# Five semaphores in turn for POOL's indirect DMAs, and keys transposed ahead of their payload in a bitonic sort

## The diff under test

Before, the gathers of `x` took two semaphores in turn (`x_in`), the scatters two (`rows_out`), the second layer's gathers two (`l_in`), and the puts one (`put_out`). After, all gathers share five semaphores in turn by chunk (`gathered`) and all scatters and puts five (`scattered`), and POOL waits for the chunk five back. In the sort, the keys' transposes are started as soon as the keys are compared, the payload's transposes follow with a semaphore of their own, and go to another PSUM bank; the first compare after a turn reads one half of the keys from PSUM itself and copies the other half only. A compare's payload swap ("end") comes behind the next flip.

```diff
+LANES = 5
+def lane_chunks(k):
+    return len(range(k, CHUNKS, LANES))
+def x_landed(n):
+    return GATHERED * (n // LANES + 1)
+def l_landed(n):
+    return GATHERED * lane_chunks(n % LANES) + 2 * GATHERED * (n // LANES + 1)
...
+    for kind, arg in stages:
+        if kind == "flip":
+            plan.append(("flip", arg, half, 0))
+            steps += len(flips_of(arg))
+        elif kind == "turn":
+            pending.append(steps)
+            turned += 1
+        else:
+            after_turn = bool(pending)
+            end_compare()
+            plan.append(("begin", arg, half, turned if after_turn else 0))
+            copies.append((steps, half, turned if after_turn else 0))
+            steps += 4 if after_turn else 3
+            half, open_compare = 1 - half, arg
+    end_compare()
...
+        turned_keys, turned_pay = psX[:, 0:SORT_COLS], psR[:, 0, 0:SORT_COLS]
...
-        x_in = [sem("x_in0"), sem("x_in1")]
+        gathered = [sem(f"gathered{k}") for k in range(LANES)]
-        rows_out = [sem("rows_out0"), sem("rows_out1")]
+        scattered = [sem(f"scattered{k}") for k in range(LANES)]
-        l_in = [sem("l_in0"), sem("l_in1")]
...
             for n in range(1, CHUNKS):
-                if n >= 2:
-                    pool.wait_ge(x_in[n % 2], GATHERED * (n // 2))
+                if n >= LANES:
+                    pool.wait_ge(gathered[n % LANES], x_landed(n - LANES))
                 for c in range(n * GROUP, (n + 1) * GROUP):
-                    gather_x(c, x_in[n % 2])
+                    gather_x(c, gathered[n % LANES])
...
-                if n >= 2:
-                    pool.wait_ge(rows_out[n % 2], GATHERED * (n // 2))
+                if n >= LANES:
+                    pool.wait_ge(scattered[n % LANES], GATHERED * (n // LANES))
...
-            for b in range(2):
-                pool.wait_ge(rows_out[b], GATHERED * CHUNKS // 2)
+            for k in range(LANES):
+                pool.wait_ge(scattered[k], GATHERED * lane_chunks(k))
...
-            def sort_turn(i, steps_done, turned):
-                steps, half = SORT_TURNS[i]
-                pe.wait_ge(steps_done, steps)
-                for what, data in enumerate((skey, spay)):
+            def sort_turn(i, steps_done, keys_done, pay_done):
+                key_steps, pay_steps, half = SORT_TURNS[i]
+                for steps, data, to, done in ((key_steps, skey, turned_keys, keys_done),
+                                              (pay_steps, spay, turned_pay, pay_done)):
+                    pe.wait_ge(steps_done, steps)
                     for k in range(2):
-                        turn = pe.transpose(psX[:, (2 * what + k) * P:(2 * what + k + 1) * P],
-                                            data[:, half, k * P:(k + 1) * P], ident[:])
-                turn.then_inc(turned, 1)
+                        turn = pe.transpose(to[:, k * P:(k + 1) * P], data[:, half, k * P:(k + 1) * P], ident[:])
+                    turn.then_inc(done, 1)
...
-                    elif kind == "take":
-                        dve.wait_ge(sort_turned, count)
-                        so.link(dve.tensor_copy(key, psX[:, 0:SORT_COLS]))
...
+                elif kind == "begin":
+                    ka, kb = halves(key, arg)
+                    if count:
+                        dve.wait_ge(keys_done, count)
+                        ka, turned_b = halves(turned_keys, arg)
+                        so.link(dve.tensor_copy(kb, turned_b))
+                    else:
+                        dve.wait_ge(so.s, so.keyed)
+                    ko, kp = halves(skey[:, 1 - half], arg)
+                    so.do(TT(swaps[half].rearrange("p (m d) -> p m d", d=arg), ka, kb, ALU.is_gt))
+                    so.masked = so.n
+                    so.do(TT(ko, ka, kb, ALU.min))
+                    so.do(TT(kp, ka, kb, ALU.max))
+                    so.keyed = so.n
```

More of the change, by code:

```diff
@@ L64 @@
 ADDS = (HALF - 1) // UPPER
-TURN_SLOTS = 1
 EARLY_SLOTS = 14
@@ L76, in sort_plan, with end_compare @@
     col_bits = SORT_COLS.bit_length() - 1
-    plan, steps, half, turns, copies = [], 4, 0, [], []
+    stages = []
     for k in range(1, SORT_BITS + 1):
[L79 to L90, removed]
-        if k > col_bits:
[L93 to L98, removed]
+        stages.append(("flip", k))
+        if k > col_bits:
+            stages.append(("turn", None))
+            stages += [("compare", 1 << (j - col_bits)) for j in range(k - 1, col_bits - 1, -1)]
+            stages.append(("turn", None))
+        stages += [("compare", 1 << j) for j in range(min(k, col_bits) - 1, -1, -1)]
+    plan, turns, copies, steps, half, turned, open_compare = [], [], [], 4, 0, 0, None
+    pending = []
+    def end_compare():
+        nonlocal steps, open_compare
+        if open_compare is not None:
+            plan.append(("end", open_compare, 1 - half, len(copies)))
+            steps += 1
+            open_compare = None
+        for key_steps in pending:
+            turns.append((key_steps, steps, half))
+        pending.clear()
+    for kind, arg in stages:
[13 more added lines that the diff above has]
+    end_compare()
     return plan, steps, half, turns, copies
@@ L117 @@
 SORT_PLAN, SORT_STEPS, SORT_END, SORT_TURNS, SORT_COPIES = sort_plan()
-def sort_slots():
[L124 to L140, removed]
-            slots.append([])
[L142 to L149, removed]
+def lane_chunks(k):
[4 more added lines that the diff above has]
+    return GATHERED * lane_chunks(n % LANES) + 2 * GATHERED * (n // LANES + 1)
+def sort_slots():
+    slots, begun = [[]], []
+    for step in SORT_PLAN:
+        slots[-1].append(step)
+        if step[0] == "begin":
+            begun.append(len(slots) - 1)
+            slots.append([])
+    return slots, begun
+SORT_SLOTS, COMPARE_SLOTS = sort_slots()
+while SORT_SLOTS[EARLY_SLOTS][0][0] != "begin":
+    SORT_SLOTS[EARLY_SLOTS - 1].append(SORT_SLOTS[EARLY_SLOTS].pop(0))
+assert not any(step[0] == "begin" and step[3] for slot in SORT_SLOTS[:EARLY_SLOTS] for step in slot)
 def graph_layers(nc, x, src, dst, attr, ew, w1, b1, w2, b2, w, fcw, fcb, bias, eye, posn, flips, out):
@@ L369, in graph_layers @@
         r_pay_copied, pay_copied = sem("r_pay_copied"), sem("pay_copied")
-        r_sort_turned, sort_turned = sem("r_sort_turned"), sem("sort_turned")
+        r_keys_turned, keys_turned = sem("r_keys_turned"), sem("keys_turned")
+        r_pay_turned, pay_turned = sem("r_pay_turned"), sem("pay_turned")
         r_sorting, r_built, r_stored, r_order_in, r_indexed, r_staged, r_unpacked = map(
@@ L416, in graph_layers @@
                   "joint_mixed", "fixed"))
-        end_row_in, end_state_in, put_out = map(sem, ("end_row_in", "end_state_in", "put_out"))
+        end_row_in, end_state_in = map(sem, ("end_row_in", "end_state_in"))
         last_rows = (P - 1) * COLS
@@ L575, in _ @@
             sp.wait_ge(carry_out[0], DMA)
-            for b in range(2):
-                sp.wait_ge(rows_out[b], GATHERED * CHUNKS // 2)
+            for k in range(LANES):
+                sp.wait_ge(scattered[k], GATHERED * lane_chunks(k))
             fill_load(0)
@@ L585, in _ @@
                 sp.wait_ge(state_out[b], DMA * CHUNKS // 2)
-            sp.wait_ge(put_out, GATHERED * CHUNKS)
+            for k in range(LANES):
+                sp.wait_ge(scattered[k], 2 * GATHERED * lane_chunks(k))
             sp.wait_ge(carry_out[1], DMA)
@@ L611, in _ @@
             for c in range(GROUP):
-                gather_x(c, x_in[0], src_i)
+                gather_x(c, gathered[0], src_i)
             pool.wait_ge(flagged, 1)
@@ L664, in _ @@
                     pool.indirect_dma_start(halves1, bass.IndirectOffsetOnAxis(ap=idx_dst[:, c:c + 1], axis=0),
-                                            rows[:, c], None).then_inc(rows_out[n % 2], DMA)
-            for b in range(2):
-                pool.wait_ge(rows_out[b], GATHERED * CHUNKS // 2)
+                                            rows[:, c], None).then_inc(scattered[n % LANES], DMA)
+            for k in range(LANES):
+                pool.wait_ge(scattered[k], GATHERED * lane_chunks(k))
             pool.wait_ge(carry_out[0], DMA)
@@ L679, in gather_l @@
                                                 bass.IndirectOffsetOnAxis(ap=idx[:, c:c + 1], axis=0)
-                                                ).then_inc(l_in[b], DMA)
+                                                ).then_inc(gathered[n % LANES], DMA)
             def put_rows(n):
@@ L687, in put_rows @@
                                             rows[:, c], None, bounds_check=bound, oob_is_err=False
-                                            ).then_inc(put_out, DMA)
+                                            ).then_inc(scattered[n % LANES], DMA)
             pool.wait_ge(idx_ready, 3)
@@ L713, in _, with copy_payload @@
         def _(act):
-            def copy_payload(k, steps_done, copied_to):
```

(71 more changed lines are left out.)

## The computation

```python
def reference(x, src, dst, edge_attr_3, edge_weight, w1, b1, w2, b2, w, fc_w, fc_b, bias):
    h = jnp.maximum(_layernorm(x, axis=-1), 0.0)
    # layer 0: R = relu(d @ w1 + b1) @ w2 + b2, Y = spherical_harmonics(rel_vec), Fj = h[src]
    #          msg = sum of NORM * einsum("euv,ef,evi,ofi->euo", R, Y, Fj, C)
    #          x = x + zeros.at[dst].add(msg)
    x = x + _L0_gnn_ref(h, edge_weight, edge_attr_3, edge_index, w1, b1, w2, b2)
    h = jnp.maximum(_layernorm(x, axis=-1), 0.0)
    # layer 1: hp = h @ w (4 heads), e = leaky_relu(a_src[src] + a_dst[dst] + fc_b)
    #          att = softmax of e over the edges of one src
    #          x = x + mean over heads of segment_sum(att * hp[dst], src) + bias
    x = x + _L1_gnn_ref(h, edge_index, w, fc_w, fc_b, bias)
    return x
```

## Where the time went without the edit

| what | value |
|---|---|
| time, median of 3 runs | 1263.53 us (1263.34 to 1264.37) |
| the profiled execution's own time | 1266.9 us |
| its span | 1265.1 us, 10544 instructions |
| POOL busy | 947.2 us (75%) |
| DVE busy | 830.3 us (66%) |
| PE busy | 535.3 us (42%) |
| ACT busy | 413.2 us (33%) |

### Profiler output for the unedited kernel

The page is one execution under the profiler, slowest core; times in us unless marked ns, Lnnn a source line. Parts: engine busy times, 40 slices in busy tenths (PEclk is TensorE's granted clock), DMA queues, the critical chain, the costliest instruction groups (busy, mean ns, idle before and its releaser), DMA issues.

```text
span 1265.1 us, 10544 instructions
## 1 busy us (share of the span) xinstructions
PE 535.3 (42%) x2732; PEld 451.2 (36%) x2732; DVE 830.3 (66%) x1957; ACT 413.2 (33%) x1375; POOL 947.2 (75%) x994
## 2 busy tenths in 40 slices
PE   1699998999931110014334244444212422130000
PEld 0488886788820000014333234444212312130000
DVE  7889997999978887158987998856362433520000
ACT  3758775887323333012222222232021211200000
POOL 7777677777777777777777777777777777777767
PEclk9999999999965555555555555555555555555555
DMA  6999997210000001245555566421201102010000
GB/s 176 222 247 247 233 244 223 44 43 14 15 13 12 14 13 25 92 122 171 179 184 197 176 207 207 153 64 49 57 18 54 52 19 57 14 42 11 12 10 12
DMA packets 149477, 124.66 MB, mean 99 GB/s; under 512 B 119829, under 2 KB 130774, under 8 KB 143205
## 3 DMA queue, kind: packets, MB, share of 16 engines
q1 hardware_dynamic: 115540, 87.96, 23.4%
q0 software_dynamic: 31568, 22.28, 8.8%
q10 hardware_dynamic: 2304, 13.72, 2.7%
HBM read 65.38 MB, written 62.09 MB: 101 GB/s over the span
## 4 chain that ended last, share of the span: by engine, by line
POOL 45%; issue 15%; POOLq 0%
POOL arena L678 29%; POOL out_dram L686 15%; POOLq L154 0%; POOL halves L664 0%; POOL end_state L704 0%; POOL out_dram L708 0%; POOLq L683 0%; POOLq L696 0%
## 5 line engine op out<-in xcount | busy, mean ns | idle before, releaser
L664 POOL DMA_INDIRECT halves<-rows,idx_dst x196 | 192.1, 980 | 61.1 <-issue 61.1
L686 POOL DMA_INDIRECT out_dram<-rows,idx_out x196 | 191.1, 975 | 62.4 <-issue 62.4
L678 POOL DMA_INDIRECT arena<-halves,idx_src x196 | 185.6, 947 | 64.9 <-issue 64.9
L678 POOL DMA_INDIRECT arena<-halves,idx_dst_s x196 | 185.3, 945 | 59.7 <-issue 59.7
L606 POOL DMA_INDIRECT rows<-in_x_dram,idx_src x182 | 173.9, 956 | 59.9 <-issue 59.9
L932 PE MATMUL psM<-w2p,arena 65*128 65x384 f32 x392 | 172.7, 528 | 32.5 <-ACT arena L766 21.8
L943 PEld LDWEIGHTS psR<-prods,ident 128*128 128x128 f32 x896 | 124.9, 197 | 39.9 <-DVE prods L1265 3.4
L1023 PE MATMUL psR<-ident,hd 128*128 128x128 f32 x112 | 30.9, 432 | 227.2 <-DVE hd L1532 227.2
L1475 DVE TENSOR_REDUCE arena<-arena 128x896 f32<-128x1792 f32 x14 | 28.4, 2032 | 147.2 <-DMA arena<-halves,idx_dst_s 147.2
L943 PE MATMUL psR<-prods,ident 128*128 128x112 f32 x896 | 123.9, 278 | 1.6 <-DVE prods L1265 1.6
L1023 PEld LDWEIGHTS psR<-ident,hd 128*128 128x128 f32 x112 | 22.7, 240 | 228.7 <-DVE hd L1532 228.7
(11 more groups left out here) (232 smaller groups left out, 1491.6 us busy)
## 6 DMA issues: line engine op xcount, KB each, us to landing
halves<-paired SPq DMA_DIRECT2D x24, 1024.0 KB, 7.0
paired<-halves SPq DMA_DIRECT2D x24, 1024.0 KB, 7.8
states<-hd ACTq DMA_DIRECT2D x14, 952.0 KB, 4.0
paired<-in_x_dram SPq DMA_DIRECT2D x24, 512.0 KB, 4.3
out_dram<-prods SPq DMA_DIRECT2D x24, 512.0 KB, 3.1
arena<-dist_row SPq DMA_DIRECT2D x14, 448.0 KB
halves<-in_x_dram SPq DMA_DIRECT2D x1, 3152.0 KB, 14.8
halves<-rows,idx_dst POOLq DMA_INDIRECT x196
```

The lines of the kernel that those rows point to most:

```text
L664: pool.indirect_dma_start(halves1, bass.IndirectOffsetOnAxis(ap=idx_dst[:, c:c + 1], axis=0), rows[:, c], None).then_inc(rows_out[n % 2], DMA)
L678: pool.indirect_dma_start(lring[:, b, k * GROUP + t], None, nodes1, bass.IndirectOffsetOnAxis(ap=idx[:, c:c + 1], axis=0)).then_inc(l_in[b ...
L686: pool.indirect_dma_start(out, bass.IndirectOffsetOnAxis(ap=idx_out[:, c:c + 1], axis=0), rows[:, c], None, bounds_check=bound, oob_is_err ...
```

## Measured

The edit saved 0.56% of the run time.

| kernel | median | runs |
|---|---|---|
| before | 1263.43 us | 4 |
| after | 1256.89 us (1255.85 to 1257.53) | 4 |

The ratio is 0.9944, with a 95% interval of 0.9933 to 0.9956: 6.5 us faster. The profiled executions lie further apart, 1266.9 us before and 1257.5 us after, spans of 1265.1 and 1255.7 us. The traces account for those 9.4 us.

What follows compares the result with a forecast made beforehand. POOL was taken to bound the kernel end to end; 0 from chunk waits, 0 from the sort, about -0.4 us at the last scatters and +0.2 us for waits left nothing measurable: 1263.3 us, range 1260.5 to 1266.0 us.

Steps and rivals of the forecast that it cites:

- Nothing at the chunk waits: At chunk starts, where POOL waits for the chunk two back: gaps are the usual 0.30 us, so 0 gained.
- The other gaps are in the middle of a group, where there is no semaphore wait, so five semaphores take nothing from them: Five longer POOL gaps inside groups of 14, longest 4.7, 3.0, 2.1 and 1.7 us: nothing gained from them.
- The sort is 9 to 18 us shorter, and off the path: DVE's sort: half to all idle time saved over 14 turns, 9 to 18 us, but 0 from the kernel's time.
- +0.2 us for the additional waits: Additional waits on five semaphores: about 0.2 us slower.
- -0.4 us as POOL's last two scatters no longer share their time with DVE's index work: POOL's last scatter (1.14 us against a usual 0.96) and the one before, freed of DVE's index work: about 0.4 us faster.
- The strongest rival that was named: Gaps inside groups, if from the instruction stream, grow (1268 us; slower, chance 0.08) or two vanish (1259 us; faster, 0.14).

## Afterwards

### Why the prediction was wrong: the five gaps were waits after all

The prediction was no change, 1263.3 us with a range of 1260.5 to 1266.0 us. The kernel took 1256.89 us, 6.5 us less.

**The main cause.** The kernel before lost 12.0 us in five stalls of POOL, long gaps inside a chunk of its 983 indirect DMAs, and the five semaphores in turn remove all five. POOL's indirect DMAs keep their descriptors in a buffer that held 113 DMAs here. When it is full, room is made up to the newest DMA on the semaphore used longest ago, and POOL goes on 1.8 us after that one has landed (1.80 to 1.83 us at all five stalls). With two semaphores in turn this was at four places the DMA two before, which had only just landed or was still in flight: stalls of 4.7, 1.7, 2.1 and 2.1 us; the puts with their single semaphore had one of 3.0 us. With five semaphores it is a DMA of some chunks ago, and the wait is empty. Four runs carry this. With the sort changed and the old semaphores the five stalls stood at the same DMAs (113, 309, 506, 618 and 954, counted from 0 over the whole run) and the ratio was 1.0002. In the kernel before with nothing changed but 24576 bytes for descriptors in place of 16384, the first, second and last stall moved by 15 DMAs each and the two others went, and that kernel took 1258.5 us in its single execution. With three semaphores no stall was left, at 1254.16 us, and with eight none either, at 1258.75 us; both times had been worked out ahead from the rule, with POOL's closing drain as the term that differs. The buffer's inner bookkeeping itself is seen in no trace, nor why POOL stands 1.8 us longer than the landing; the rule is what fits all places and lengths of stalls in eight kernels.

**"Nothing at the chunk waits."** Right. At the start of a chunk the gap was 0.30 us, so the kernel's own waits for the chunk two back cost nothing, and it was 0.30 us as well with the waits five back. (Only the gathers of `x` and the scatters have such a wait. Before a chunk of layer 1's gathers POOL waits for DVE to have joined the rows of the chunk two back, in both kernels.)

**"The other gaps are in the middle of a group, where there is no semaphore wait, so five semaphores take nothing from them."** This is the step that failed. The gaps had been seen and added up (15.4 us with the first gather's), and they were written off because the program has no wait instruction there. A gap that the profile puts down to "issue" is one whose releaser the profile doesn't show, not one without a releaser. Two things were to be seen in the trace. They stood before the second DMA of a chunk each time, not anywhere in it. And counted in DMAs the first came at 113, the second 113 behind the first scatter, the third 113 behind the first gather of layer 1, the next 112 further: a count that comes back is a capacity. The missed term is 12.0 us.

**"The sort is 9 to 18 us shorter, and off the path."** The size was right: 13 us; DVE's idle time at the 14 turns fell from 17.4 to 8.0 us, and the copies, now of half the keys, from 5.9 to 4.1 us. That it was off the path was right for the kernel before, and the sort's change alone gave 1.0002. But its margin was small: indices at 507.5 us against a last scatter that ended at 510.9 us, and the prediction treated it as settled. With the five semaphores and the old sort the stalls were gone, and the first gather waited 7.1 us for the indices. That kernel took 1260.3 us against 1264.3 us of the kernel before beside it (ratio 0.9983, 0.9963 to 1.0002, so barely apart from no change). The shorter sort takes off about 3 us more, as the first gather starts 2.6 us earlier; by itself it takes off nothing.

**"+0.2 us for the additional waits."** The five semaphores have a price, but it is 3.5 us and lies elsewhere, at the end: POOL's closing drain, the instruction that ends its program, ends 4.8 us behind the last landing in place of 1.3 us. It grows with the DMAs that the rule leaves in the buffer, 2.5 us with three semaphores and 7.1 us with eight. By the drain alone three semaphores should beat five by 2.3 us. The medians differ by 2.7 us and the gains over the kernel before measured beside each by 2.3 us; the intervals of the two ratios (0.9915 to 0.9948, 0.9933 to 0.9956) still overlap.

**"-0.4 us as POOL's last two scatters no longer share their time with DVE's index work."** The gain didn't come. Those two took 1.12 and 1.14 us before and 0.96 and 0.95 us after, but the index work only moved 12 us ahead, beside earlier scatters, and one of them took 1.95 us in place of the usual 0.96: 1.0 us lost for 0.3 us won. POOL's busy time over the whole run still went from 947.2 to 945.9 us, 1.3 us less; no run isolates where from.

**The sum, from the two traces.** 12.0 us of stalls and 1.3 us of busy time gone, about 0.3 us lost as POOL's first gather starts 0.3 us later, 0.2 us as the first gather of layer 1 waits 2.1 in place of 1.9 us for the last scatter to land, and 3.5 us lost in the drain: 9.3 us against spans that differ by 9.4 us. The medians differ by 6.5 us. The profiled execution of before, 1266.9 us, is 3.5 us above its median; further executions of that kernel took 1262.1 to 1266.1 us. The first stall waits for a DMA that landed late, 4.2 us after its instruction's end where those of the four other stalls took 1.1 to 1.6 us, and with the sort changed alone it landed after 4.6 us and the stall was 5.2 us in place of 4.7. So it may be what varies. That is only argued.

**The range.** The strongest rival that was named, stalls of an instruction stream that move about, had 1259 us as its good side, and the range stopped at 1260.5 us. The measured time lies below both: the stalls had a cause that the change touched, and all five went at once.

### What to carry to other kernels

When one engine is busy with a long row of equal instructions, number them and ask at which counts its few long gaps stand: a count that repeats points at a buffer that fills, even if the profile says only "issue". For long rows of indirect DMAs from POOL in chunks like these 14 use three semaphores in turn, not one or two, so that making room never has to wait for a DMA just issued; more than three gave nothing here and made the closing drain longer. What counts is how far back that DMA lies: one or two back cost 1.4 to 4.9 us over the usual gap, three back 0.2 to 0.7 us, and 16 back or more nothing. And when a stall is taken from the critical engine, ask of each stage that was "off the path" how many microseconds its margin is, since the gain ends where the margin does.

### What the runs showed of the hardware that was not expected

- POOL's indirect DMAs of 128 rows stalled first at the 114th with 16384 bytes per partition for descriptors, and at the 129th with 24576 bytes. Half as much again bought 15 DMAs, so past 128 something else seems to be the limit; it was measured at this one size only.
- The semaphore that a DMA increments is not only for whoever waits on it. Which one it is decided how far room is made, and so whether POOL stood for 1.7 to 5.2 us. POOL went on 1.80 to 1.83 us behind the landing of that DMA at ten stalls of two kernels, and 1.97 to 1.98 us at three with the larger buffer.
- POOL's closing drain costs about 0.08 us for each DMA whose room has not been made yet, even if all have landed: 1.3 us with 29, 7.1 us with 100.
